# Second attention of a small decoder: steps dealt anew, and twice the products of zeros beside the inverse's pieces

**Profiler page.** One profiled execution on the slowest core, in us unless ns is written; L12 is line 12 of the kernel. 1 busy time (PEld: TensorE's weight loads), 2 busy tenths in 40 slices (PEclk: granted clock), 3 DMA queues, 4 the chain that ended last, 5 costly groups with the idle time before them and its releaser, 6 DMA issues. The chain is left out here.

```text
span 1025.1 us, 20336 instructions
## 1 busy us (share of the span) xinstructions
PE 803.8 (78%) x6966; PEld 561.4 (55%) x6979; DVE 649.8 (63%) x1621; ACT 415.4 (41%) x1146; POOL 316.7 (31%) x535
## 2 busy tenths in 40 slices
PE   7899533799999999981877697795874326999996
PEld 4799423466666666651755475574653214555553
DVE  3468577453535444414635976877888594888887
ACT  2433131233333333331379766575520053444443
POOL 0200100344445444433445734264000000444441
PEclk9999765799999999995989968798665656999998
DMA  4000072166565643223592506000000201344441
GB/s 155 6 2 1 15 253 96 32 156 177 135 151 108 154 104 48 49 32 90 79 168 50 66 3 94 2 3 1 3 2 2 98 16 62 108 123 126 131 127 41
DMA packets 65114, 78.66 MB, mean 77 GB/s; under 512 B 20838, under 2 KB 54758, under 8 KB 64774
## 3 DMA queue, kind: packets, MB, share of 16 engines
q1 hardware_dynamic: 56006, 64.83, 24.3%
q0 software_dynamic: 9024, 12.71, 7.2%
HBM read 57.66 MB, written 11.74 MB: 68 GB/s over the span
## 5 line engine op out<-in xcount | busy, mean ns | idle before, releaser
L873 PE MATMUL ps<-e_w,e_xgt 128*128 x376 | 159.8, 549 | 1.4 <-ACT e_xgt L924 1.4
L1568 ACT ACTIVATE a_e<-ps,a_nmax 128x128 f32<-128x128 f32 (+1 forms) x256 | 104.3, 420 | 79.6 <-DVE a_nmax L1614 79.4
L1888 POOL TENSOR_TENSOR e_wb<-e_staged,one 128x768 bf16<-128x768 f32 x44 | 64.6, 1467 | 132.4 <-PE ps L1980 132.4
L822 POOL DMA_INDIRECT e_total<-e_y,e_ids x47 | 75.6, 1608 | 77.3 <-DMA e_total<-e_y,e_ids 41.3
L1614 DVE TENSOR_REDUCE a_nmax<-ps 128x2 f32<-128x256 f32 (+1 forms) x128 | 65.3, 553 | 52.1 <-PE ps L1429 50.7
L1441 PE MATMUL ps<-ident,a_e 128*128 128x128 f32 x384 | 65.9, 318 | 36.7 <-ACT a_et L1591 35.5
L1027 DVE COPY e_id_back<-ps 128x2 f32<-128x2 f32 x47 | 7.5, 159 | 136.2 <-PE ps L852 136.2
L873 PEld LDWEIGHTS ps<-e_w,e_xgt 128*128 128x128 f32 x376 | 68.8, 193 | 41.0 <-issue 38.7
L894 PE MATMUL ps<-e_w,e_ht 128*128 x376 | 89.5, 381 | 1.3 <-ACT e_ht L933 0.8
L814 POOL DMA_INDIRECT e_xg<-e_rows,e_ids x47 | 49.1, 1044 | 132.2 <-DVE e_ids L1030 129.1
L2027 ACT ACTIVATE e_sg<-ps 128x512 bf16<-128x512 f32 x96 | 57.3, 597 | 76.7 <-PE ps L1997 65.5
(11 more groups left out here) (273 smaller groups left out, 1658.8 us busy)
## 6 DMA issues: line engine op xcount, KB each, us to landing
e_staged<-in_e_w SPq DMA_DIRECT2D x48, 384.0 KB, 3.0
a_lt<-a_et SPq DMA_DIRECT2D x54, 128.0 KB, 5.6
e_w<-in_e_gate SPq DMA_DIRECT2D x16, 384.0 KB, 3.6
e_w<-in_e_up SPq DMA_DIRECT2D x16, 384.0 KB, 4.9
e_w<-in_e_down SPq DMA_DIRECT2D x16, 384.0 KB, 5.2
a_lt<-a_dqk SPq DMA_DIRECT2D x18, 128.0 KB, 5.3
x<-in_x SPq DMA_DIRECT2D x1, 1024.0 KB, 8.7
e_w<-in_e_gate SPq DMA_DIRECT2D x16, 64.0 KB, 3.5
```

Source lines behind the costliest of these rows:

```text
L822: pool.indirect_dma_start(out=tables.total[:, :], out_offset=bass.IndirectOffsetOnAxis(ap=ids[:, b:b + 1], axis=0), in_=y[:, b % 2, :], in ...
L873: last = pe.matmul(k.ps[:, 2 * (b % 2) + m, 0:H0], xgt[:, b % 2, c, :], w[:, bass.ds(expert_of[b] % W0RING, 1), at:at + H0].rearrange("p a ...
L1568: last = act.activation(e[:, at % 2, i, cols], bank[:, cols], ACT.Exp, bias=nmax[:, kind, head + i, t:t + 1], accum_out=den[:, kind, b % 2 ...
L1888: pool.tensor_tensor(self.w[:, j, :], self.staged[:, j, :], self.k.one[:].broadcast_to([P, WCOLS]), ALU.mult)\
```

**Starting point.**

- time, median of 3 runs: 1028.21 us (1027.62 to 1029.23)
- the profiled execution: 1026.9 us, span 1025.1 us
- busy, TensorE / its weight loads: 803.8 us (78%) / 561.4 us (55%)
- busy, VectorE / ScalarE / GpSimd: 649.8 us (63%) / 415.4 us (41%) / 316.7 us (31%)

**Computes.**

```python
def _L1_attn_ref(hidden_states, Wq, Wk, Wv, Wb, bb, Wo):   # 4 samples, T = 256 tokens, H = 16 heads of D = 16
    ...
    q, k = _rope(q, k)
    s = jnp.einsum('bihd,bjhd->bhij', k, k) * scale         # strictly lower triangle only
    ...
    L = p * beta.transpose(0, 2, 1)[..., None]              # p: softmax of s by rows
    A = L + jnp.eye(T, dtype=L.dtype)[None, None]
    u = jax.scipy.linalg.solve_triangular(A, v.transpose(0, 2, 1, 3), lower=True)
    sc = jnp.einsum('bihd,bjhd->bhij', q, k) * scale        # causal
    ...
    attn = jax.nn.softmax(sc, axis=-1)
    o = jnp.einsum('bhij,bhjd->bihd', attn, u).reshape(B, T, HID)
    return o @ Wo
```

**Patch.** The schedule is dealt anew: the turning of the diagonal blocks is cut in two (steps 10 and 11), scaling moves to 12, the turning of the inverse to 24, solving to 25 to 32, the heads' outputs to 33 and 34. The weighing moves to 35 and, in VectorE's loop, ahead of the inverse's pieces; the projection is cut into two halves, one at the end of TensorE's steps 36 and 37, where it stood whole ahead of the scores of 37; the addition moves to 38. ScalarE copies two of the four quarters of each solved row to `u`, and has a semaphore of its own for it. GpSimd inverts the diagonal halves of the last sample too. In the steps 1 to 8 of each sample but the first, each of the two products with zeros is made twice.

```diff
-        FACTORS, TURN_S, TURN_BLOCKS, S_IN, SCALE_BLOCKS = 9, 10, 10, 11, 11
-        HALVES = {12: range(0, 4), 13: range(4, 8), 14: range(8, 12), 15: range(12, 15)}
+        FACTORS, TURN_S, TURN_BLOCKS, S_IN, SCALE_BLOCKS = 9, 10, (10, 11), 12, 12
...
-        TURN_INVERSE = 23
-        SOLVE = {24 + s: s for s in range(BLOCKS1)}
+        TURN_INVERSE = 24
+        SOLVE = {25 + s: s for s in range(BLOCKS1)}
...
-        ATTEND = {32: FOURS[0:2], 33: FOURS[2:4]}
-        INVERT_DEN, TURN_DEN, OUT_DEN, WEIGH_O, PROJECT, ADD = 32, 33, 34, 36, 37, 37
+        ATTEND = {33: FOURS[0:2], 34: FOURS[2:4]}
+        INVERT_DEN, TURN_DEN, OUT_DEN, WEIGH_O, PROJECT, ADD = 32, 33, 34, 35, (36, 37), 38
...
@@ GpSimd's loop over the samples
-                    if b == B - 1:
-                        continue
                     pool.wait_ge(scaled, b + 1)
...
@@ TensorE: scores
-                        pe.matmul(bank[:, 0:E1COLS], identb[:], nothing[:].broadcast_to([P, E1COLS]), start=False, stop=False,
-                                  skip_group_check=True)
+                        for _ in range(2 if b >= 1 and 1 <= n <= HN // 2 else 1):
+                            pe.matmul(bank[:, 0:E1COLS], identb[:], nothing[:].broadcast_to([P, E1COLS]), start=False,
+                                      stop=False, skip_group_check=True)
...
@@ TensorE: solve_rest (the same in solve_block and attend)
                     pe.wait_ge(u_out, solved(b, s, part))
+                    pe.wait_ge(u_out_act, solved(b, s, part))
...
@@ TensorE's loop over the steps
-                    if due(step, PROJECT) >= 0:
-                        project(due(step, PROJECT))
                     if step < PAIRS:
                         scores(step // PAIRS1, step % PAIRS1)
...
+                    for t in range(TPB):
+                        if due(step, PROJECT[t]) >= 0:
+                            project(due(step, PROJECT[t]), t)
...
@@ ScalarE
+                def out_u(b, s, part):
+                    t, q = s // 4, s % 4
+                    rows = slice(BLOCK * q, BLOCK * (q + 1))
+                    act.wait_ge(u_product, solved(b, s + 1, part))
+                    some = slice(places(b, part)[0] // 2, (places(b, part)[-1] + 1) // 2)
+                    for g in range(2, 4):
+                        to = u[rows, t, :, :].rearrange("p (a g) (z d) -> p g a z d", g=4, d=HD)[:, g, some, 0:4:3, :]
+                        last = act.activation(to, k.ps[BLOCK * g:BLOCK * (g + 1), bank_of(part),
+                                                       256 + 2 * some.start * HD:256 + 2 * some.stop * HD]
+                                              .rearrange("p (a z d) -> p a z d", z=2, d=HD), ACT.Copy)
+                    last.then_inc(u_out_act, done_by(b))
...
                 for step in range(LAST):
+                    for b, row in events(step - 1, SOLVE):
+                        for part in parts(b):
+                            out_u(b, row, part)
                     done = due(step, OUT_DEN)
...
@@ VectorE: out_u
-                    for g in range(4):
+                    for g in range(2):
...
@@ VectorE's loop over the steps
-                    for b, columns in events(step, HALVES):
-                        if b == B - 1:
-                            invert_halves(b, columns)
+                    if due(step, WEIGH_O) >= 0:
+                        weigh_o(due(step, WEIGH_O))
                     for b, steps in events(step, REST):
                         invert(b, steps)
...
                         invert_den(due(step, INVERT_DEN))
-                    if due(step, WEIGH_O) >= 0:
-                        weigh_o(due(step, WEIGH_O))
                     if due(step, ADD) >= 0:
                         add(due(step, ADD))
```

More of the change, by code:

```diff
@@ L1114, in attention1 @@
         v_in = sem("v_in")
-        r_product, r_ready, u_product, u_out = sem("r_product"), sem("r_ready"), sem("u_product"), sem("u_out")
+        r_product, r_ready, u_product = sem("r_product"), sem("r_ready"), sem("u_product")
+        u_out, u_out_act = sem("u_out"), sem("u_out_act")
         o_product, o_ready, den_ready, den_turned, den_out, wo_product, added = (
@@ L1365, in diagonal @@
                     if n == 0 and b >= 1:
-                        pool.wait_ge(blk_turned, b)
+                        pool.wait_ge(blk_turned, 2 * b)
                     for q in range(P // BLOCK):
@@ L1488, in solve_block @@
                             pe.wait_ge(u_out, 16 * b)
+                            pe.wait_ge(u_out_act, 16 * b)
                             pe.wait_ge(o_product, b)
@@ L1502, in attend @@
                         pe.wait_ge(u_out, 16 * (b + 1))
+                        pe.wait_ge(u_out_act, 16 * (b + 1))
                         pe.wait_ge(et_out, 2 * PAIRS1 * (b + 1))
@@ L1523, in turn_den, with project @@
                     last.then_inc(den_turned, 1)
[L1525 to L1531, removed]
+                def project(b, t):
+                    if t == 0:
+                        pe.wait_ge(o_ready, b + 1)
+                    for c in range(KC):
+                        last = pe.matmul(k.ps[:, 7, t * C:(t + 1) * C], ot[:, c, t * P:(t + 1) * P], wo[:, c, :],
+                                         start=c == 0, stop=c == KC - 1, skip_group_check=True)
+                    if t == TPB - 1:
+                        last.then_inc(wo_product, 1)
                 pe.wait_ge(const_set, 13)
@@ L1592, in out_e @@
                            .then_inc(et_out, 1)
+                def out_u(b, s, part):
[9 more added lines that the diff above has]
+                    last.then_inc(u_out_act, done_by(b))
+                act.wait_ge(u_zeroed, 1)
                 for step in range(LAST):
+                    for b, row in events(step - 1, SOLVE):
+                        for part in parts(b):
+                            out_u(b, row, part)
                     done = due(step, OUT_DEN)
@@ L1630, in factors, with turn_blocks @@
                                       ALU.mult).then_inc(s_ready, 1)
[L1632 to L1638, removed]
+                def turn_blocks(b, half):
+                    if half == 0:
+                        dve.wait_ge(diag_out, 8 * (HN // 2) * (b + 1))
+                        if b >= 1:
+                            dve.wait_ge(d_done, b)
+                    some = slice(HB * half, HB * (half + 1))
+                    dve.transpose(blk[:, :, some].rearrange("p r c -> p c r"),
+                                  dg[:].rearrange("p q i t c -> p c (q i t)")[:, some, :]).then_inc(blk_turned, 1)
                 def bring_s(b):
@@ L1647, in scale_blocks @@
                 def scale_blocks(b):
-                    dve.wait_ge(blk_turned, b + 1)
+                    dve.wait_ge(blk_turned, 2 * (b + 1))
                     dve.wait_ge(s_in, b + 1)
@@ L1689, in invert @@
                             link(last)
[L1691 to L1700, removed]
                 def right_side(b, s, part):
@@ L1762, in _ @@
                             right_side(b, row, part)
-                    if due(step, TURN_BLOCKS) >= 0:
-                        turn_blocks(due(step, TURN_BLOCKS))
+                    for half in range(2):
+                        if due(step, TURN_BLOCKS[half]) >= 0:
+                            turn_blocks(due(step, TURN_BLOCKS[half]), half)
                     if due(step, S_IN) >= 0:
```

**After the run.** Run time went down by 1.3%.

The changed kernel takes 1014.14 us (median of 4 runs, 1014.07 to 1014.87) against 1028.72 us before, 14.6 us less: a ratio of 0.9871, 95% interval 0.9852 to 0.9891. The profiled execution took 1014.16 us, with a span of 1012.0 us (1026.9 and 1025.1 us before). Over the span VectorE is busy for 626.2 us (649.8 before), ScalarE for 431.4 us (415.4), GpSimd for 332.0 us (316.7) and TensorE for 802.4 us (803.8).

The account below looks back on a forecast made before the run. VectorE was taken to pace most steps of the second attention. From 1028 us, 13 (holes), 9 (copies of `u`) and 5 (diagonal halves) came off and 2 (later solving) was added: about 1003 us, 8 times in 10 between 990 and 1017.

Parts of the forecast that it names:

- The holes: Second attention, around the output projection and third sample's addition: waits of 5.4, 5.5 and 1.9 us close, about 13 us.
- The diagonal halves of the last sample on GpSimd: Last sample: moving them off VectorE, about 8 us with subtractions, gains 5 us, since TensorE's chain then limits those steps.
- ScalarE's share of the copies of `u`: Solving: halving VectorE's copies gains 0.25 us in each of 24 steps, 6 us, plus 3 us in the last sample's solve.
- The second products of zeros: 48 added products of at most 374 ns fall where TensorE waits for VectorE: no cost, no gain from clock.
- The forecast's upper bound: Slow case for the added products of zeros: they delay the scores by their full 18 us.
- a late GpSimd: Last sample's diagonal halves: GpSimd may finish late, a reason given with the count of 5 us for that move.
- solving a step later: End of the attention: the later solve costs about 2 us.

**Why the prediction was right in direction and too high in size.**

The forecast was 1003 us, 25 us less than before, in a range of 990 to 1017 us; the kernel took 1014.1 us, 14.6 us less. The main cause is the closed holes: the output projection had stood ahead of the scores in TensorE's step and had waited for a weighing that came last in VectorE's step, and moving these two alone takes 13.2 us off (1029.25 to 1016.03 us). In what follows a step is that of one pair of heads, counted from 0 to 63, from the start of its maxima to the start of the next.

*The holes, forecast 13 us.* Measured 13.2 us with this part alone, in a 95% interval of 10 to 15 us. The two steps that held them fell from 9.04 and 8.99 us to 2.90 and 2.91 us in the changed kernel, and to 4.20 and 2.92 us with this part alone. The maxima did not wait for TensorE there any more: the weighing comes while TensorE still has turns to make, and the halves of the projection stand behind the turns, ahead of which TensorE waits for ScalarE in any case (1.1 to 1.3 us). That 13 us and 13.2 us agree so closely is in part luck. The two profiled executions are 9.6 us apart. Of this the two stretches with the holes give 9.5 us, the end of the attention 1.0 us and the unchanged code behind it, at a higher clock, 2.1 us, while the code ahead of the attention took 2.8 us longer.

*The diagonal halves of the last sample on GpSimd, forecast 5 us.* Right in kind and near in size. Added to the moved projection, this part raised the gain from 13.2 to 17.8 us, by 4.6 us (with intervals that touch); with the halves alone put back on VectorE the changed kernel took 1022.1 us, 8.0 us more, clear of the noise. Three steps that VectorE had paced fell from 15.7 to 11.6 us.

*ScalarE's share of the copies of `u`, forecast 9 us: the step that failed.* It counted 6 us in 24 steps of solving beside scores and 3 us in the last sample's solve. The last sample's solve did gain: from its first copy to its last it takes 16.6 us instead of 20.6 us, 4 us. Beside scores nothing was gained. TensorE waits for both copiers, and ScalarE reaches its copies only after the two copies of `et` (the turned exponentials), 0.88 us, that its program puts first; TensorE stood 10.9 us in all for them, 10.0 us of it in eight waits beside scores, where before it had stood 4.5 us for VectorE's copies. The forecast had seen that ScalarE's copies queue, but not that TensorE waits for the later of the two. The six steps 56 to 61, with TensorE at its full clock throughout, take 20.6 us with ScalarE's copies and 19.7 us with all copies back on VectorE. The three stretches of solving beside scores take 100.7 us, and 94.9 us with all copies on VectorE, in one profile each. Two kernels with single zeros show the same difference: 100.8 us with ScalarE's copies, 93.6 us without. The whole kernel with all copies on VectorE took 1011.4 us, with runs from 1002 to 1016 us, so that no net gain of this part is shown.

The Trainium skill states in "TensorE: Matmul & The Clock Gate", section "Architectural detail: the array is 16× 32×32, not 1× 128×128", that the queues of ScalarE and VectorE are strictly first in, first out. The trace agrees: ScalarE began its copy of `u` at 604.98 us, right behind the copies of `et`, though VectorE had copied the same product from 604.01 us on.

*The second products of zeros, forecast neither cost nor gain.* With each made once the kernel takes 1012.25 us (1009.15 to 1015.94): a difference that the runs do not carry. The forecast's upper bound for them, 18 us from 48 times 374 ns, was not one: 374 ns is a mean, and at the lower clock such a product takes 0.50 us. The granted clock moved rather than rose for good. It was full beside the inverse's pieces (1.00 against 0.84 from 640 to 660 us), but not because of the second products: with single zeros steps 34 to 39 run at 1.00 too. In the solve behind, from step 40 to step 48, it was 0.65 on average, with 38.67 us for the stretch, against 0.79 and 32.80 us before, and 0.80 and 34.10 us with single zeros. Over all three solves beside scores double and single zeros come out alike, 100.7 and 100.8 us. The changed kernel, the one before, and the changed one with single zeros:

```profile
653.48:692.15 38.67, 35.72 (x756) 27.03 (x757) 22.40 (x63) 25.96 (x107) 13.97 (x41) 0.65 0.01 3
```

```profile
653.74:686.54 32.80, 30.95 (x780) 23.08 (x781) 23.48 (x77) 22.19 (x90) 12.45 (x32) 0.79 0.01 3
```

```profile
653.75:687.85 34.10, 29.81 (x754) 22.65 (x755) 22.60 (x62) 25.95 (x107) 13.85 (x39) 0.80 0.01 3
```

*Costs that the forecast left out or set too low.* First, ScalarE's new wait at the head of its loop moved the load of its function table. Before, the load ran while TensorE made the first scores; after, it stands behind the wait for the first maxima. The kernel before, then the changed one:

```profile
514.79 1.28 ACT L1568 ACT_TABLE_LOAD   x1 [1.19 <-PEq L1184]
518.12 0.37 ACT L1568 ACTIVATE a_e<-ps,a_nmax 128x128 f32<-128x128 f32 x1 [2.05 <-DVE a_nmax L1614]
```

```profile
519.39 1.28 ACT L1572 ACT_TABLE_LOAD   x1 [4.85 <-DVE a_nmax L1634]
520.68 0.37 ACT L1572 ACTIVATE a_e<-ps,a_nmax 128x128 f32<-128x128 f32 x1
```

The next step took 6.10 us instead of 4.48 us. With ScalarE's copies taken out and the wait kept it took 6.10 us still, and with the wait taken out too (and the second zeros, which come only 16 steps later) 4.48 us again: 1.6 us. The Trainium skill gives about 1283 ns for such a load in "ScalarE: Activation LUTs", section "What ACT_TABLE_LOAD costs"; the trace agrees with 1.28 us.

Second, scaling a step later starts GpSimd's halves later. For the first sample they start at 554.86 us instead of 549.93 us. Its steps last only 2.4 to 3.1 us, so the halves end too late, and VectorE waits:

```profile
568.49 0.26 POOL L1353 TENSOR_TENSOR a_inv<-a_inv,a_d_prod 128x28 f32<-128x28 f32 x1
...
568.85 1.00 DVE L1706 TENSOR_TENSOR a_prod<-a_inv,a_blk 128x768 f32<-128x768 f32 x1 [1.94 <-POOL a_inv L1353]
```

Step 17 took 4.99 us instead of 2.91 us; it took 2.99 us with projection and halves moved and no more, and 5.10 us with the later steps but without ScalarE's copies and second zeros. The prediction had named a late GpSimd only for the last sample. Third, solving a step later was set at 2 us at the end. From the last maxima to the first solved row of the last sample the changed kernel takes 28.6 us (743.23 to 771.87 us), and with only projection and halves moved 23.8 us (737.76 to 761.53 us). That is 4.9 us at this place, and shorter steps before it give back some of it: with the later steps, but without ScalarE's copies, its wait and the second zeros, the 63 steps before take 214.3 us instead of 220.6 us.

One such shorter step is that of the inverse's last piece, where the turning no longer follows it (step 23: 5.58 to 3.38 us, with step 24, to which the turning moved, 7.41 to 6.41 us). All in all the two parts that worked are worth 17.8 us by themselves (ratio 0.9839, interval 0.9817 to 0.9862), the whole change 14.6 us (0.9871, 0.9852 to 0.9891). The intervals touch, so that the remaining parts cost some 3 to 4 us is likely and not shown. How these split between the later steps, ScalarE's copies and the clock stays open: without ScalarE's copies, its wait and the second zeros the kernel took 1012.9 us, in runs from 1008 to 1020 us. In the profiled executions, one each, the attention from the first maxima to the last addition takes 278.7 us in the changed kernel, 274.4 us with the two parts alone and 272.2 us with the later steps but without those three, against 289.3 us before. That points away from the later steps and at ScalarE's part, but runs so far apart do not show it. And 3.4 us of the changed kernel's gain in the profile, which no term of the forecast names, lie behind the attention, where the same 36 products of TensorE took 3.98 us instead of 7.40 us at a higher clock.

**What to carry to other kernels.**

Look for the task that one engine does first and whose input another engine makes last in its step: moving both by a place took 13 us off here. Work that is split onto a less busy engine is only as early as that engine's program order lets it be, so compare where it stands in the order before counting half of its time as saved. A wait added at the head of an engine's loop can carry a table load with it, 1.6 us here. And when a whole kernel gets faster, look also at the stretches that were not edited: here 3.4 of 13.1 us lie there, with the clock.

**What the runs showed of the hardware.**

TensorE fell to its lower clock in the middle of a solve without a long pause ahead of it. In the changed kernel the products with zeros take 0.33 us at 658.64 us and 0.50 us at 663.24 us, and between 650 and 663 us the longest idle time of TensorE that the timeline shows is 1.56 us, a wait for ScalarE's copy of `u` that ends at 660.63 us; its last work had been small products, of 32 rows by 16 columns among others. A step of solving beside scores lasts 2.6 to 4.7 us at the full clock and mostly 4.5 to 5.05 us at the lower one. Where in a solve the fall comes shifts with small edits: in the second solve it lies in step 40 before, in step 42 after, and in step 45 with all copies on VectorE. The whole change repeats within 0.8 us over four runs, while the changed kernel with single zeros spreads over 7 us, with VectorE's copies over 14 us. The spread goes with the clock: with VectorE's copies the runs of 1002.1, 1009.6, 1013.2 and 1016.4 us had mean granted clocks of 0.893, 0.886, 0.885 and 0.876.

GpSimd's small products of the diagonal halves, of 28 to 112 columns, take 381 ns on average against 289 ns on VectorE, 1.3 times as long. Here, where VectorE paced the steps, moving the last sample's to GpSimd gained 4.6 to 8 us.
